# Self and cross attention over eight sequences a unit instead of four, with a new order of copies and exponentials in three stages

### What is the reference?

```python
# stage ip (20 heads of 8): the text part of the context is all 64 rows
q = split(x @ Wq.T); k = split(ctx @ Wk.T); v = split(ctx @ Wv.T)
x = merge(softmax(q k^T / sqrt(8)) v) @ Wo.T + bo + x
# stages self and cross (20 heads of 64)
n = layer_norm(x, ln1_g, ln1_b); x = x + attention(n, n,   a1_*)
n = layer_norm(x, ln2_g, ln2_b); x = x + attention(n, ctx, a2_*)
#   attention: softmax(q k^T / 8) v, merged, @ wo + bo
# stage ff
a, gate = split(layer_norm(x, ln3_g, ln3_b) @ w1 + b1); x = a * gelu(gate) @ w2 + b2 + x
```

### Which lines change?

In self and cross a unit is now four heads of all eight sequences, five to a group; scores, maxima, differences, exponentials, sums, inverses and products go over 1,024 columns at once, every other step. The product is written in place into `e`, which has three buffers. The two transposes and copies of a unit stand in two steps, and its values are multiplied in one block of 64. The rings of queries and keys go from five buffers to four. In ScalarE's order the copies of values stand ahead of the exponential. At a group's start the first transpose of the normalised input stands ahead of the score, and the first query projection waits for the second half of the split only at its last matmul. In cross the second half of the context is turned in a bank of `out` and not of `proj`, and the values of unit 2 wait until VectorE has split it. Statistics, roots and normalisation come one to three steps earlier, the four output projections stand in steps 5 to 7 and not 4 and 5. In ip, the exponential is issued at the end of its own step, `spread_x` in step 2 and not 0, sums are kept in step 0 and not 1, and `divide` stands ahead of the maximum.

```diff
-RING = 5
+RING = 4
+QUADS = 5
-        self.e = [sb(f"e{i}", [P, 2, 4, 64]) for i in range(2)]
-        self.prob = [sb(f"prob{i}", [P, 2, 4, 64]) for i in range(2)]
+        self.e = [sb(f"e{i}", [P, 2, 8, 64]) for i in range(3)]
...
-            c_bank = [sm.y, sm.proj[1]]
+            c_bank = [sm.y[:], sm.out[:, 0, :]]
...
# POOL, attention
+                    x, late = divmod(s, 2)
-                    if s == 6 and front:
+                    if s == 4 and front:
                         ln.inverse_root(pool, g + 1)
                     if s == 8 and front:
                         ln.affine(pool, g + 1)
+                    if late and (front if x >= 1 else tail):
+                        sm.normalise(pool, *before(g, x, 1))
...
# ACT, attention
+                    if front:
                         queries_in(g, s)
+                    if not late and three:
+                        output(*before(g, x, 3), 0)
+                        if x != 3:
+                            output(*before(g, x, 3), 1)
+                    if s == 7 and front:
+                        output(g, 0, 1)
                     if front:
                         keys_in(g, s)
-                    if s > 0 and (front if s >= 2 else tail):
-                        sm.exponential(act, *back(g, s, 2), 64 ** -0.5)
-                    if s > 0 and (front if s >= 4 else tail):
-                        sm.copy(act, *back(g, s, 4))
+                    if two:
+                        sm.copy(act, *before(g, x, 2), late)
                     if front:
                         values_in(g, s)
+                    if not late and one:
+                        sm.exponential(act, *before(g, x, 1), 64 ** -0.5)
...
# DVE, attention
+                    if s == 0 and front:
+                        ln.rest_lo(dve, sm.proj, g, 0)
+                    if not late and one:
+                        sm.maximum(dve, *before(g, x, 1))
+                    if s == 0 and front:
+                        ln.rest_lo(dve, sm.proj, g, 1)
+                    if not late and one:
+                        sm.shift(dve, *before(g, x, 1))
                     if s == 0 and front and cross:
                         for c in range(2):
                             dve.wait_ge(c_rounded, 2 * g + c + 1)
...
+                    if late and one:
+                        sm.add_up(dve, *before(g, x, 1))
+                        sm.invert(dve, *before(g, x, 1))
...
# PE, attention
+            def times_values(g, w):
+                pe.wait_ge(sm.copied, 2 * (g * QUADS + w) + 2)
...
+                if cross and w == 2:
+                    pe.wait_ge(c_split, 2 * min(g + 2, GROUPS))
...
+                    if s == 0 and front:
+                        turn(g, 0)
                     if s > 0 and front:
                         project_queries(g, s)
-                    if s in (4, 5) and tail:
-                        project_out(g - 1, 2 * (s - 4))
-                    if front if s >= 2 else tail:
-                        score(*back(g, s, 2))
+                    if s in (5, 6, 7) and tail:
+                        project_out(g - 1, {5: 0, 6: 2, 7: 3}[s])
+                    if not late and one:
+                        score(*before(g, x, 1))
                     if s == 0 and front:
-                        for part in range(2):
-                            turn(g, part)
+                        turn(g, 1)
                         if cross:
                             turn_context(g, 0)
                             turn_context(g, 1)
+                    if s == 0 and two:
+                        sm.transpose(pe, identity, *before(g, x, 2), 0)
+                    if s == 0 and front:
+                        project_queries(g, s)
+                    if not late and three:
+                        times_values(*before(g, x, 3))
                     if front:
                         project_keys(g, s)
+                    if s > 0 and two:
+                        sm.transpose(pe, identity, *before(g, x, 2), late)
...
# ip, ACT: exponential(g, s) at the end of step s, spread_x at s == 2, keep_sums(g - 1, 0) at s == 0
-                    if one:
-                        exponential(*before(g, s, 1))
-                    if s == 1 and tail:
-                        keep_sums(g - 1, 0)
+                    if s == 2 and ahead:
+                        spread_x(g + 1)
+                    if s == 0 and tail:
+                        keep_sums(g - 1, 0)
+                    if s > 0 and front:
+                        exponential(g, s)
...
# ip, DVE
+                    if s in (1, 2) and tail:
+                        divide(g - 1, s - 1)
                     if front:
                         maximum(g, s)
                         shift(g, s)
```

More of the change, by code:

```diff
@@ L201, in __init__ @@
         self.proj = [pb(f"proj{i}") for i in range(2)]
-        self.top = sb("top", [P, 2, 2, 4])
-        self.total = sb("total", [P, 2, 2, 4])
-        self.inverse = sb("inverse", [P, 2, 2, 4])
-        self.e = [sb(f"e{i}", [P, 2, 4, 64]) for i in range(2)]
-        self.prob = [sb(f"prob{i}", [P, 2, 4, 64]) for i in range(2)]
-        self.probT = [sb(f"probT{i}", [P, 4, 2, 64]) for i in range(2)]
+        self.top = sb("top", [P, 2, 8])
+        self.total = sb("total", [P, 2, 8])
+        self.inverse = sb("inverse", [P, 2, 8])
+        self.e = [sb(f"e{i}", [P, 2, 8, 64]) for i in range(3)]
+        self.probT = sb("probT", [P, 2, 4, 2, 64])
         self.scored = sem("scored")
@@ L239, in add_up @@
[L239 to L260, removed]
-           .then_inc(self.copied, 1)
@@ L263, in normalise @@
[L263 to L270, removed]
-                           ALU.mult).then_inc(self.normed, 1)
[L273 to L277, removed]
+        return self.scores[:].rearrange("p r (q j) -> p r q j", j=64)
@@ new lines, in maximum, with shift @@
+    def maximum(self, dve, g, w):
+        dve.wait_ge(self.scored, g * QUADS + w + 1)
+        dve.tensor_reduce(self.top[:], self.scored_keys(), axis=AX.X, op=ALU.max).then_inc(self.topped, 1)
+    def shift(self, dve, g, w):
+        g3, w3 = (g, w - 3) if w >= 3 else (g - 1, w if w == 2 else w + 3)
+        dve.wait_ge(self.topped, g * QUADS + w + 1)
+        if real(g3):
+            dve.wait_ge(self.transposed, 2 * (g3 * QUADS + w3) + 2)
+        dve.tensor_tensor(self.e[w % 3][:].rearrange("p r q j -> p (r q) j"),
+                          self.scores[:].rearrange("p r (q j) -> p (r q) j", j=64),
+                          self.top[:].rearrange("p r q -> p (r q)").unsqueeze(2).broadcast_to([P, 16, 64]),
+                          ALU.subtract).then_inc(self.shifted, 1)
@@ new lines, in add_up, with invert @@
+    def add_up(self, dve, g, w):
+        g1, w1 = before(g, w, 1)
+        dve.wait_ge(self.exped, g * QUADS + w + 1)
+        if real(g1):
+            dve.wait_ge(self.inverted, g1 * QUADS + w1 + 1)
+        dve.tensor_reduce(self.total[:], self.e[w % 3][:], axis=AX.X, op=ALU.add).then_inc(self.summed, 1)
+    def invert(self, dve, g, w):
+        g1, w1 = before(g, w, 1)
+        dve.wait_ge(self.summed, g * QUADS + w + 1)
+        if real(g1):
+            dve.wait_ge(self.normed, g1 * QUADS + w1 + 1)
+        dve.reciprocal(self.inverse[:], self.total[:]).then_inc(self.inverted, 1)
@@ new lines, in exponential, with copy @@
+    def exponential(self, act, g, w, scale):
+        act.wait_ge(self.shifted, g * QUADS + w + 1)
+        act.activation(self.e[w % 3][:], self.e[w % 3][:], ACT.Exp, scale=scale).then_inc(self.exped, 1)
+    def copy(self, act, g, w, z):
+        g1, w1 = before(g, w, 1)
+        act.wait_ge(self.transposed, 2 * (g * QUADS + w) + z + 1)
+        if real(g1):
+            act.wait_ge(self.valued, g1 * QUADS + w1 + 1)
+        act.activation(self.probT[:, z, :, :, :].rearrange("p k c i -> p (k c i)"), self.turned[:], ACT.Copy)\
+           .then_inc(self.copied, 1)
@@ new lines, in normalise, with transpose @@
+    def normalise(self, pool, g, w):
+        pool.wait_ge(self.inverted, g * QUADS + w + 1)
+        e = self.e[w % 3][:].rearrange("p r q j -> p (r q) j")
+        pool.tensor_tensor(e, e, self.inverse[:].rearrange("p r q -> p (r q)").unsqueeze(2).broadcast_to([P, 16, 64]),
+                           ALU.mult).then_inc(self.normed, 1)
+    def transpose(self, pe, identity, g, w, z):
+        n = 2 * (g * QUADS + w) + z
+        pe.wait_ge(self.normed, g * QUADS + w + 1)
+        if n > 0:
+            pe.wait_ge(self.copied, n)
@@ L278, in transpose @@
         for k in range(4):
             r, t = divmod(k, 2)
+            first = 4 * z + 2 * t
             last = pe.transpose(self.turned[:, k * P:(k + 1) * P],
-                                self.prob[u % 2][:, r, 2 * t:2 * t + 2, :].rearrange("p q j -> p (q j)"), identity[:])
+                                self.e[w % 3][:, r, first:first + 2, :].rearrange("p q j -> p (q j)"), identity[:])
         last.then_inc(self.transposed, 1)
```

(119 more changed lines are left out.)

59 lines of the change are left out of this document (17 added, 42 removed).

### Where does the old version spend its time?

The page is one execution under the profiler, slowest core; times in us unless marked ns, Lnnn a source line. Parts: engine busy times, 40 slices in busy tenths (PEclk is TensorE's granted clock), DMA queues, the critical chain, the costliest instruction groups (busy, mean ns, idle before and its releaser), DMA issues. The chain is left out here.

```text
span 2937.5 us, 93804 instructions
## 1 busy us (share of the span) xinstructions
PE 2757.3 (94%) x39168; PEld 2292.7 (78%) x39168; DVE 1521.5 (52%) x2929; ACT 1533.1 (52%) x2798; POOL 855.2 (29%) x744
## 2 busy tenths in 40 slices
PE   6788988799999999999999999999999999998999
PEld 4566766678888888788877888888888888887888
DVE  4666766755454445444554444444444444444554
ACT  4555555455556556555664555555555555553222
POOL 2333333322232223222331222222222222223343
PEclk7899998889999999999999999999999999999999
DMA  2121121121000000000012000000000100001221
GB/s 75 46 59 43 43 60 46 40 56 31 24 20 15 15 24 20 15 15 24 16 31 70 24 30 22 23 22 22 22 22 22 31 22 22 22 16 47 59 63 50
DMA packets 132912, 97.99 MB, mean 33 GB/s; under 512 B 5088, under 2 KB 132576, under 8 KB 132576
## 3 DMA queue, kind: packets, MB, share of 16 engines
q1 hardware_dynamic: 123936, 82.97, 9.8%
q10 hardware_dynamic: 8640, 9.70, 1.2%
HBM read 71.69 MB, written 20.97 MB: 32 GB/s over the span
## 5 line engine op out<-in xcount | busy, mean ns | idle before, releaser
L269 POOL TENSOR_TENSOR cross_sm_prob<-cross_sm_e,cross_sm_inverse 128x512 f32<-128x512 f32 x160 | 167.2, 1045 | 832.1 <-DVE cross_sm_inverse L249 825.0
L269 POOL TENSOR_TENSOR self_sm_prob<-self_sm_e,self_sm_inverse 128x512 f32<-128x512 f32 x160 | 167.3, 1046 | 671.4 <-DVE self_sm_inverse L249 671.4
L241 DVE TENSOR_REDUCE cross_sm_total<-cross_sm_e 128x8 f32<-128x512 f32 x160 | 109.3, 683 | 193.1 <-ACT cross_sm_e L253 193.1
L747 PEld LDWEIGHTS self_sm_y<-self_wo,self_outs 128*128 128x128 f32 x1280 | 182.3, 192 | 6.7 <-issue 1.4
L747 PE MATMUL self_sm_y<-self_wo,self_outs 128*128 128x160 f32 x1280 | 186.5, 302 | 1.0 <-DVE ln_xo L450 1.0
L227 DVE TENSOR_REDUCE cross_sm_top<-cross_sm_scores 128x8 f32<-128x512 f32 x160 | 110.4, 690 | 147.9 <-PE cross_sm_scores L715 144.3
L747 PEld LDWEIGHTS cross_sm_y<-cross_wo,cross_outs 128*128 128x128 f32 x1280 | 180.3, 190 | 7.0 <-issue 1.4
L747 PE MATMUL cross_sm_y<-cross_wo,cross_outs 128*128 128x160 f32 x1280 | 184.6, 300 | 1.1 <-DVE ln_xo L450 1.0
L583 ACT ACTIVATE cross_outs<-cross_sm_out 128x512 f32<-128x512 f32 x160 | 95.7, 598 | 159.4 <-PE cross_sm_out L735 159.4
L583 ACT ACTIVATE self_outs<-self_sm_out 128x512 f32<-128x512 f32 x160 | 95.6, 598 | 158.1 <-PE self_sm_out L735 158.0
L566 ACT ACTIVATE cross_keys<-cross_sm_proj 128x512 f32<-128x512 f32 x160 | 95.6, 598 | 157.0 <-PE cross_sm_proj L683 156.9
(11 more groups left out here) (202 smaller groups left out, 7640.6 us busy)
## 6 DMA issues: line engine op xcount, KB each, us to landing
x<-ln_xo SPq DMA_DIRECT2D x48, 320.0 KB, 2.5
ln_x<-x SPq DMA_DIRECT2D x48, 320.0 KB, 2.9
ln_xr<-x SPq DMA_DIRECT2D x48, 320.0 KB, 3.1
ip_c_x<-in_ctx SPq DMA_DIRECT2D x16, 512.0 KB, 5.5
cross_c_x<-in_ctx SPq DMA_DIRECT2D x16, 512.0 KB, 4.0
ip_x<-in_x SPq DMA_DIRECT2D x16, 320.0 KB, 4.1
ln_xr<-in_x SPq DMA_DIRECT2D x16, 320.0 KB, 3.7
out<-ln_xo SPq DMA_DIRECT2D x16, 320.0 KB, 2.4
```

The lines of the kernel that those rows point to most:

```text
L241: dve.tensor_reduce(self.total[:, u % 2, :, :], self.e[u % 2][:], axis=AX.X, op=ALU.add)\
L269: pool.tensor_tensor(self.prob[r][:], self.e[r][:], self.inverse[:, r, :, :].unsqueeze(3).broadcast_to([P, 2, 4, 64]), ALU.mult).then_inc( ...
L747: last = pe.matmul(sm.y[:, 0:DIM], outs[:, 2 * w + z, block], wo_sb[:, u, :], start=u == 0, stop=u == UNITS - 1)
```

### What were the times without the change?

| | value |
|---|---|
| profiled execution | 2939.34 us |
| its span | 2937.5 us |
| PE busy | 2757.3 us, 94% |
| ACT busy, DVE busy, POOL busy | 1533.1, 1521.5, 855.2 us |
| 600 to 1100 us (self), of 500 us | PE 483.41, ACT 294.46, DVE 258.44, POOL 142.86 us |
| 1640 to 2100 us (cross), of 460 us | PE 453.01, ACT 242.55, DVE 207.05, POOL 115.78 us |
| granted clock in those two | 0.99 and 1.00 of full speed |
| maximum over 512 columns (self), over 1,024 (ip) | 690 ns, 1224 ns |
| exponential or copy of 512 columns on ACT | about 0.60 us |
| 32 score matmuls in a step of self | next block's first weight load 0.46 us after the first of theirs |
| PE self_sm_proj waits for DVE ln_hi | 10.2 us, 16 times |

### What was predicted before the run?

TensorE was taken to bound all touched stages, leaving seams and waits to win: 42 (seams) + 20 (self) + 30 (ip) - 10 (cross) - 13 (stalls, surprises) = 69 us, so about 2875 us, range 2835 to 2920.

### What happened to the run time?

The edit saved 3.1% of the run time.

The changed kernel takes 2852.31 us (median of four, 2846.32 to 2855.51) against 2943.11 us before, a ratio of 0.9689 with a 95% interval of 0.967 to 0.9708: 91 us less. Beside another set of runs of the kernel before it came out at 0.9674 (0.9653 to 0.9694).

The account below looks back on a forecast made before the run.

Parts of the forecast that it names:

- That TensorE bounds every stage and only its seams and waits can be won: Stages touched: TensorE busy 483.41 of 500 us in self, 453.01 of 460 in cross; only block seams and waits winnable.
- The first stage: In ip, earlier sums and quotients and a later spread give back about 30 us of waits for quotients and exponentials.
- Fewer seams in self and cross: Self and cross: 160 fewer pairs of small blocks, 0.25 to 0.3 us each, save about 40 to 45 us.
- Waits at the group's start in self: Self: transposes' 17.9 us wait for GpSimd's normalised input and first projection's 10.2 us for the split; 20 us counted.
- The waits of cross: Cross: 16.4 us at the context's transposes go, unit 2's values wait 27 us for VectorE; net loss 10 us.
- Stalls by ScalarE's bunched work: Two output copies and a long exponential in one step stall TensorE 0.1 us for each pair, 8 us.
- the way to the other side: ScalarE's bunched copies and exponential stall TensorE 0.6 us in each of 160 pairs, 96 us, giving 2965 us.
- the 13 us set aside for stalls and surprises: Deduction from the gain: 8 us for new TensorE stalls by ScalarE's bunched work plus 5 us for surprises.

### Why was the prediction right, and which of its terms were off?

**The outcome.** Forecast were 2875 us in a range of 2835 to 2920 us, faster with a chance of 0.88. Measured were 2852.3 us, 91 us faster and not 69. The main cause of the gain is the order of ScalarE and VectorE at the start of each group of the first stage: with that stage's new order alone the kernel took 2872.7 us against 2938.9 us, 66 of the 91 us. The units of eight sequences, the greater part of the edit, bring the other 26 to 31 us.

**That TensorE bounds every stage and only its seams and waits can be won: right.** VectorE, ScalarE and GpSimd lost 195 us of work together. In the first stage, where the kernel gained most, they lost under 5 us, and TensorE's idle time fell by 43.4 us. In cross they lost 101 us of work, and the stage didn't become shorter.

**The first stage, forecast at 30 us: mis-sized, 66 us.** The mechanism was named (an earlier sum and quotient, a later spread of x), and the term took under half of the two waits of 47.3 us for the exponential and 22.1 us for the quotients, with no reason given for that share. Two things were missed. First, the waits formed a chain. In a group's step 0 ScalarE waited 3.23 us for the load of x, the exponential stood behind it, and VectorE's quotients behind a sum that waited for the exponential. With the spread moved alone the kernel gained 13 us and the wait for quotients grew from 22.1 to 34.1 us; with the quotients moved alone it gained 20 us and the wait for the exponential grew from 47.3 to 56.1 us; with both it gained 49 us, and TensorE's idle time in the stage fell by 32 us where the two moves alone took 4 and 9 us. Putting each exponential at the end of its own step, ahead of the rounding of weights, gave 17 us more. Second, a wait of TensorE costs more than its length: after 2.94 us of waits in one group the granted clock was 0.60 of full speed for 4.10 us, and the same matmuls took 4.26 us instead of 2.90 us. Over the stage 43.4 us of the gain are idle time and 20.2 us busy time of the same matmuls, at a mean granted clock of 0.94 in place of 0.90. The prediction counted waits at their length only.

**Fewer seams in self and cross, forecast at 42 us: about right.** What was forecast is that 160 fewer pairs of small blocks save 0.25 to 0.3 us each. Two steps of self take 8.77 us in the changed kernel where they took 9.00 us, and two steps of cross with the same matmuls 10.56 us where they took 10.88 us. The changed kernel's steps in self:

```profile
989.19 1.16 PE L724 MATMUL self_sm_scores<-self_keys,self_queries 64*64 64x64 f32 x64
990.17 1.11 PE L745 MATMUL self_sm_out<-self_sm_probT,self_values 64*64 64x64 f32 x64
991.22 0.50 PE L694 MATMUL self_sm_proj<-ln_hi,self_w_hi 128*128 128x512 f32 x1
991.55 0.39 PE L694 MATMUL self_sm_proj<-ln_hi,self_w_lo 128*128 128x512 f32 x1
...
997.96 0.75 PE L724 MATMUL self_sm_scores<-self_keys,self_queries 64*64 64x64 f32 x36
```

From score to score it is 8.77 us. The block of 128 small matmuls takes 2.03 us to the keys, and two blocks of 64 took 1.09 us each, 2.18 us; the first keys matmul still takes 0.33 us where its followers take 0.23, but once in two steps. By 0.23 us in 80 pairs and 0.32 us in the other 80 the seams are worth 44 us, an estimate from one pair in each stage. The Trainium skill, TensorEngine Tiling (Array Packing), section Key Properties, says that a change of the tiling mode drains the engine, and the small matmuls (64 by 64) between full ones agree with it. It isn't the only seam: behind the four transposes, which use the full array like the projections, the first values matmul takes 0.32 us to the next start where its followers take 0.23. The price of a seam is read from the distances of starts. With the values' block moved behind the values' projection, which makes one more seam in every second step, the kernel was 189 us slower, most of it for waits on ScalarE: in one pair of steps the seam cost 0.37 us and the waits 1.33 us.

**Waits at the group's start in self, forecast at 20 us: about right, nearly all of it by one of the two.** The 17.9 us for the normalised input went to nothing. The wait for the split into a high and a low part, 10.2 us before, stayed at 7.9 us, with 1.5 us for its first half beside it: it mostly moved from the first to the last matmul of the first projection, since VectorE's maximum now stands ahead of the second half. Together with the seams a steady group went from 59.16 to 56.59 us.

**The waits of cross, forecast as a net loss of 10 us: right in kind and near in size, 12.8 us; that cross gains was wrong.** The 16.4 us at the context's transposes went and 29.2 us for the split context came, 1.94 us at a time in 15 groups. With its half of the seams the sum had cross some 11 us faster; the traces have it 4.0 us slower. Here too the clock was missed: in some groups it fell behind the wait. One such group and one without, in the changed kernel:

```profile
1871.78 1.89 PE L745 MATMUL cross_sm_out<-cross_sm_probT,cross_values 64*64 64x64 f32 x64 [1.94 <-DVE cross_c_lo L646]
...
1941.05 1.16 PE L745 MATMUL cross_sm_out<-cross_sm_probT,cross_values 64*64 64x64 f32 x64 [1.94 <-DVE cross_c_lo L646]
```

The stretches behind those two waits, with the granted clock in the third column from the end:

```profile
1871.70:1875.90 4.20, 4.12 (x70) 3.59 (x71) 0.00 (x0) 1.08 (x2) 0.00 (x0) 0.59 0.07 24
1941.00:1943.70 2.70, 2.65 (x71) 2.34 (x72) 0.00 (x0) 1.09 (x2) 0.00 (x0) 1.00 0.13 43
```

Most groups of cross take 67.77 us and four take 69.27 (five, and other ones, in a second profiled execution of the same kernel); before, a steady group took 68.56.

**The ends of the stages: not in the prediction, about 15 us lost.** Longer units make a longer tail once there are no projections left to hide it. From the last group's first transposes to the next stage's, self took 84.1 us before and 90.2 us after, cross 92.2 us and 101.2 us. The end of cross after, where before the waits were 1.63 us at most and the first output projection took 2.98 us:

```profile
2553.64 0.63 PE L283 MATMUL cross_sm_turned<-identity_sb,cross_sm_e 128*128 128x128 f32 x4 [1.79 <-ACT cross_sm_probT L266]
2554.98 1.99 PE L745 MATMUL cross_sm_out<-cross_sm_probT,cross_values 64*64 64x64 f32 x64 [0.71 <-ACT cross_sm_probT L266]
2558.01 1.11 PE L283 MATMUL cross_sm_turned<-identity_sb,cross_sm_e 128*128 128x128 f32 x4 [1.05 <-POOL cross_sm_e L272]
...
2564.38 4.88 PE L757 MATMUL cross_sm_y<-cross_wo,cross_outs 128*128 128x160 f32 x20 [0.72 <-ACT cross_outs L591]
```

The same stretch by its clock:

```profile
2554.60:2568.20 13.60, 9.99 (x150) 8.85 (x151) 1.35 (x2) 3.69 (x7) 3.39 (x2) 0.50 0.01 1
```

The values' blocks take 1.99 us where they usually take 1.16, and the first output projection 4.88 us for 2.98 before, and the granted clock was 0.50 over these 13.60 us, which begin in the wait of 0.71 us; in the kernel before it was 1.00 over the end of cross. With TensorE busy for 9.99 us of them, about 5 of cross's 9 us are the clock, an estimate from that row. The longer end, the new wait and the slower groups ate the seams' gain in cross; the loss at the ends was read from the two traces and not tried by a run.

**Stalls by ScalarE's bunched work, forecast at 8 us and named as the way to the other side: it didn't come about, but it is real.** In the changed kernel TensorE waits 3.6 us for self's queries over the whole stage. With the values' matmuls moved behind the values' projection, and their output copies with them next to the long exponential, the kernel took 3037.4 us against 2848.4 us, and TensorE waited 39.4 us for self's queries alone. The time that the prediction gave for this case, 2965 us, is 2 us off its own terms: 96 us in the place of the 8 give 2963 us.

**Luck in the total.** The time lies in the range in part because errors offset each other: the first stage gave 36 us more than its term, while the ends of the stages (about 15 us) and the four slower groups of cross (6 us) had no term of their own and were covered by the 13 us set aside for stalls and surprises.

### What carries over to other kernels?

Look at the bounding engine's waits as a chain: ask for each what it hands its time to when it is gone, and see whether two moves together give more than their sum (here 13 and 20 us alone, 49 us together). On an in-order engine an instruction that waits for a fresh load holds everything behind it; put it where the load has long landed. Larger units save seams in the steady state and pay at the ends of each stage, so count both.

### What did the runs show of the hardware?

- The same wait is followed by a lower clock in some groups and not in others. Behind the 1.94 us wait of cross the granted clock was 1.00 in one group and 0.59 over 4.2 us in another. By their length (67.77 or 69.27 us) four groups were of the second kind, at 1.5 us each; a second execution of the same kernel had five.
- Where TensorE had waited twice (1.55 and 1.39 us, 0.66 us of work between), the clock's loss of 1.36 us was nearly half of the waits' own length.
- In self a reduction over 1,024 columns took 1222 ns where two over 512 took 688 ns each, which is part of the 116 us of work that VectorE lost over the kernel, none of it on the path.
